# An MoE block on one core: AHEAD from 4 to 3, low parts and two roots from GpSimd to VectorE

**Trace summary.** One profiled execution on the slowest core, in us unless ns is written; L12 is line 12 of the kernel. 1 busy time (PEld: TensorE's weight loads), 2 busy tenths in 40 slices (PEclk: granted clock), 3 DMA queues, 4 the chain that ended last, 5 costly groups with the idle time before them and its releaser, 6 DMA issues.

```text
span 299.0 us, 6956 instructions
## 1 busy us (share of the span) xinstructions
PE 285.5 (95%) x2217; PEld 265.0 (89%) x2217; DVE 234.8 (79%) x675; ACT 203.7 (68%) x448; POOL 172.6 (58%) x174
## 2 busy tenths in 40 slices
PE   8999899999999999999999999999999999999971
PEld 8757678779999989999999999999999999998850
DVE  4998975869466749888989898989898989764493
ACT  3677678652222447899999999999989988864300
POOL 3568877777777704597555555555555555555330
PEclk9999999999999999999999999999999999999998
DMA  6915374111558721678787877777777877611797
GB/s 195 300 59 153 111 251 128 54 56 50 159 158 268 293 83 37 227 240 268 238 272 242 257 234 264 252 247 250 249 248 254 251 250 251 228 40 48 259 377 206
DMA packets 40532, 59.85 MB, mean 200 GB/s; under 512 B 5360, under 2 KB 24432, under 8 KB 40272
## 3 DMA queue, kind: packets, MB, share of 16 engines
q1 hardware_dynamic: 35696, 49.44, 53.2%
q0 software_dynamic: 4800, 9.97, 9.3%
HBM read 45.24 MB, written 15.17 MB: 202 GB/s over the span
## 4 chain that ended last, share of the span: by engine, by line
PE 53%; POOL 17%; DVE 9%; issue 9%; DMA 6%; ACT 3%; SPq 1%; POOLq 0%; DVEq 0%; ACTq 0%
PE bank L1260 19%; POOL slot_x L393 15%; PE bank L1036 10%; PE bank L1037 10%; PE bank L1038 10%; PE bank L1235 3%; DMA x_all<-in_x 2%; DMA wide<-result 2%; DVE x_all L1013 2%; POOL rstd L377 1%; DVE stats L658 1%; DMA result<-h_sb,wide 1%; POOL result L399 1%; DVE shift L668 1%; DMA slot_x<-wide,slot 1%
## 5 line engine op out<-in xcount | busy, mean ns | idle before, releaser
L399 POOL DMA_INDIRECT result<-h_sb,wide x86 | 85.3, 992 | 66.6 <-ACT h_sb L572 52.3
L1036 PE MATMUL bank<-xT_hi 128*128 128x256 f32 x258 | 83.0, 322 | 0.2 <-DVE xT_lo L949 0.2
L1260 PE MATMUL bank<-down,wide 128*128 128x128 f32 x516 | 78.4, 275 | 0.0
L393 POOL DMA_INDIRECT slot_x<-wide,slot x64 | 63.1, 986 | 21.3 <-issue 18.1
L566 ACT ACTIVATE gate_sb<-bank,down 128x256 f32<-128x256 f32 x129 | 61.3, 475 | 19.2 <-PE bank L1038 18.1
L1038 PE MATMUL bank<-xT_hi,xT_lo 128*128 128x256 f32 x258 | 72.7, 282 | 0.0
L1037 PE MATMUL bank<-xT_lo,xT_hi 128*128 128x256 f32 x258 | 72.5, 281 | 0.0
L1260 PEld LDWEIGHTS bank<-down,wide 128*128 128x128 f32 x516 | 68.2, 191 | 0.3 <-DVE wide L955 0.2
L955 DVE SCALAR_TENSOR_TENSOR wide<-bank,down,gate_sb 128x256 f32<-128x256 f32 x129 | 61.5, 477 | 3.5 <-ACT gate_sb L566 1.8
L1036 PEld LDWEIGHTS bank<-xT_hi 128*128 128x128 f32 x258 | 49.1, 190 | 0.6 <-DVE xT_lo L949 0.6
L1037 PEld LDWEIGHTS bank<-xT_lo,xT_hi 128*128 128x128 f32 x258 | 49.0, 190 | 0.0
(11 more groups left out here) (128 smaller groups left out, 492.4 us busy)
## 6 DMA issues: line engine op xcount, KB each, us to landing
up<-in_expert SPq DMA_DIRECT2D x43, 384.0 KB, 3.2
down<-in_expert SPq DMA_DIRECT2D x43, 259.0 KB, 3.9
wide<-slot_x SPq DMA_DIRECT2D x43, 132.0 KB
wide<-result SPq DMA_DIRECT2D x8, 512.0 KB, 8.1
out<-x_all SPq DMA_DIRECT2D x8, 256.0 KB, 3.4
slot_x<-in_pads SPq DMA_DIRECT2D x12, 132.0 KB
x_all<-in_x SPq DMA_DIRECT2D x3, 512.0 KB, 6.1
wide<-wide SPq DMA_DIRECT2D x3, 512.0 KB, 3.6
```

Of the source, the lines that this page charges most:

```text
L393: nc.gpsimd.indirect_dma_start(slot_x, bass.IndirectOffsetOnAxis(ap=slot[:, k, t:t + 1], axis=0), wide[k][:, t, :], None).then_inc(pushed[ ...
L399: nc.gpsimd.indirect_dma_start(result, bass.IndirectOffsetOnAxis(ap=xs_sb[j % ROW_RING][:, s, D:D + 1].bitcast(u32), axis=0), ys_sb[:, j % ...
L1036: mm(dst, w_high, x_high, start=True, stop=False)
L1260: last = mm(bank[u][:, s * D:(s + 1) * D], eact[:, u, c, s * P:(s + 1) * P], e2_sb[j % WEIGHT_RING][:, W_DOWN + c * D:W_DOWN + (c + 1) * D ...
```

**Timings so far.**

| | before |
|---|---|
| median of 3 runs | 299.88 us |
| the profiled execution's own time | 300.81 us |
| its span in the trace | 299.0 us |
| TensorE (PE) busy | 285.5 us (95%) |
| VectorE (DVE) busy | 234.8 us (79%) |
| ScalarE (ACT) busy | 203.7 us (68%) |
| GpSimd (POOL) busy | 172.6 us (58%) |
| granted TensorE clock, mean | 0.996 |
| chain that ended last | PE 53%, POOL 17%, DVE 9%, issue 9%, DMA 6% |

**Computes.**

```python
xn = layernorm(x)
# attention branch: linear attention with a causal mask, no softmax
q, k, v = mlp_q(xn), mlp_k(xn), mlp_v(xn)          # gelu(xn @ W1 + b1) @ W2 + b2, each 128 -> 128 -> 128
attn = layernorm((tril(q @ k.T) / scale) @ v) * ln_w + ln_b
# feed-forward branch
ys = geglu(xn @ Ws1 + bs1) @ Ws2 + bs2             # the shared expert, 128 -> 2*256 -> 128
logits = (xn @ Wr + br) / 1.5                      # 12 experts, the best 2 are taken, weights by softmax
yr = sum over the 2 chosen e of  w_e * (geglu(xn @ We1[e] + be1[e]) @ We2[e] + be2[e])   # 128 -> 2*384 -> 128
out = x + attn + ys + yr
```

**Patch.**

`AHEAD` goes from 4 to 3, so that one shared unit goes from the front of the expert tiles to behind them; the order of the last additions, loads and stores is adapted (GpSimd adds batches 1 and 4 instead of 1 and 5). The low parts of batches 0 and 1 go from GpSimd to VectorE. The roots of groups 3 and 4 go from GpSimd's `pow` to VectorE, as a guess by integer arithmetic and three Newton steps, 11 small instructions each, set between the instructions that choose the experts of another group (`choose_and_root`). GpSimd's loop of pushes then has no other work in it. `a_normal` goes by batch, and that of batch 2 stands before `place(0)`. Left out of the diff below: the buffers of the row parts `xsT` of the expert tiles now share a place with `w1_hi` and `w1_lo` instead of `xT_hi` and `xT_lo`, and `lnb_bs2` is made in place.

```diff
+GUESS = float(0x5F3759DF)
+ROOTS = 3
...
 UP_BANKS = (4, 5, 6, 7)
-AHEAD = 4
+AHEAD = 3
 PAIRS = ((6, 7), (0, 1), (4, 5))
...
 EARLIER = AHEAD + 2 * BATCH
-SUMMED = {2: EARLIER + 3, 3: EARLIER + 6, 4: EARLIER + 9, 6: EARLIER + 12, 7: EARLIER + 14}
-DOWN_FREE = {6: EARLIER + 1, 7: EARLIER + 4}
-POOL_SUMS = {1: EARLIER, 5: EARLIER + 4}
+SUMMED = {2: EARLIER + 4, 3: EARLIER + 7, 5: EARLIER + 10, 6: EARLIER + 13, 7: EARLIER + 15}
+DOWN_FREE = {5: EARLIER + 1, 6: EARLIER + 2, 7: EARLIER + 5}
+POOL_SUMS = {1: EARLIER, 4: EARLIER + 2}
 SUMS = (0,)
 SUM_BANK = 4
-LOADS = (1, 2, 3, 4, 5, 0, 6, 7)
-STORES = (2, 1, 3, 4, 6, 5, 0, 7)
+LOADS = (1, 2, 3, 4, 5, 6, 0, 7)
+STORES = (1, 2, 3, 4, 5, 6, 0, 7)
 C_ID = 0
...
                 nc.gpsimd.tensor_tensor(rstd[:, at], var_eps[:, at], half_neg[:, at], ALU.pow).then_inc(a_rstd, 1)
-            def a_low(b):
-                pool.wait_ge(a_hi, b + 1)
-                at = slice(b * SEQ, (b + 1) * SEQ)
-                nc.gpsimd.tensor_tensor(xT_lo[:, at], xnT[b], xT_hi[:, at].bitcast(fp32), ALU.subtract).then_inc(a_low_pool, 1)
             def push(g, k):
...
             a_root(1)
-            a_low(0)
             a_root(2)
-            a_low(1)
             pool.wait_ge(numbered, TOP)
-            push(0, 0)
-            a_root(3)
-            push(0, 1)
-            push(1, 0)
-            a_root(4)
-            push(1, 1)
-            for g in range(2, len(GROUPS)):
+            for g in range(len(GROUPS)):
                 push(g, 0)
...
                     act.wait_ge(a_lg, b - 3)
-                    if b < 6:
-                        act.wait_ge(a_low_pool, b - 3)
-                    else:
-                        act.wait_ge(a_lo, b - 5)
+                    act.wait_ge(a_lo, b - 3)
                 nc.scalar.activation(xnT[b], bank[4 + b % 2][:, :], ACT.Copy).then_inc(a_st, 1)
...
                 if m == 0:
+                    lean_of(0)
                     a_normal(2)
-                    lean_of(0)
                 if n < 2:
...
                 at = tiles_of(g)
-                dve.wait_ge(a_rstd, g + 1)
+                if g < ROOTS:
+                    dve.wait_ge(a_rstd, g + 1)
+                else:
+                    rooted()
                 nc.vector.scalar_tensor_tensor(shift[:, at], mean[:, at], -1.0, rstd[:, at], ALU.mult, ALU.mult).then_inc(a_shift, 1)
-            def a_normal(g):
-                for b in range(GROUPS[g][0], ready(g)):
-                    for t in range(b * TPB, b * TPB + 2):
-                        last = nc.vector.tensor_scalar(xn[:, t, :], x_all[:, t, :], mean[:, t:t + 1], rstd[:, t:t + 1],
-                                                       ALU.subtract, ALU.mult)
-                    last.then_inc(a_xn, 1)
+            def a_normal(b):
+                for t in range(b * TPB, b * TPB + 2):
+                    last = nc.vector.tensor_scalar(xn[:, t, :], x_all[:, t, :], mean[:, t:t + 1], rstd[:, t:t + 1],
+                                                   ALU.subtract, ALU.mult)
+                last.then_inc(a_xn, 1)
+            roots = [0]
+            def rooting(ins):
+                roots[0] += 1
+                ins.then_inc(r_root, 1)
+            def rooted():
+                dve.wait_ge(r_root, roots[0])
+            def root_half(g):
+                at = tiles_of(g)
+                dve.wait_ge(a_var, g + 1)
+                rooting(nc.vector.tensor_scalar(shift[:, at].bitcast(i32), var_eps[:, at].bitcast(i32), 1, None, ALU.arith_shift_right))
+            def root_guess(g):
+                at = tiles_of(g)
+                rooted()
+                rooting(nc.vector.tensor_scalar(rstd[:, at].bitcast(i32), shift[:, at].bitcast(i32), -1.0, GUESS, ALU.mult, ALU.add))
+            def root_square(g):
+                at = tiles_of(g)
+                rooted()
+                rooting(nc.vector.tensor_tensor(diff[:, at], rstd[:, at], rstd[:, at], ALU.mult))
+            def root_slope(g):
+                at = tiles_of(g)
+                rooted()
+                rooting(nc.vector.scalar_tensor_tensor(diff[:, at], diff[:, at], -0.5, var_eps[:, at], ALU.mult, ALU.mult))
+            def root_step(g):
+                at = tiles_of(g)
+                rooted()
+                rooting(nc.vector.scalar_tensor_tensor(rstd[:, at], diff[:, at], 1.5, rstd[:, at], ALU.add, ALU.mult))
             def a_low(b):
...
                 begun(last)
-            def choices(g):
+            def chosen(g):
                 q = Group(g)
...
                     last = nc.vector.tensor_tensor(q.et(q.choice[:, k, :]), q.expert_no, q.over_e(q.best_at[:, :, k]), ALU.is_equal)
-                step(last)
-                step(nc.vector.tensor_tensor(marks[g][:, :, 1:q.n + 1], q.et(q.choice[:, 0, :]), q.et(q.choice[:, 1, :]), ALU.add))
+                begun(last)
+            def marked(g):
+                q = Group(g)
+                settle()
+                begun(nc.vector.tensor_tensor(marks[g][:, :, 1:q.n + 1], q.et(q.choice[:, 0, :]), q.et(q.choice[:, 1, :]), ALU.add))
+            def counted(g):
+                q = Group(g)
+                settle()
                 nc.vector.tensor_tensor_scan(cum[g][:, :, :].rearrange("p e t -> p (e t)"), keep[GROUPS[g][1] - 1],
...
                 nc.vector.tensor_tensor(gap[:, q.at], q.best[:, :, 1], q.best[:, :, 0], ALU.subtract).then_inc(r_gap, 1)
+            def carried(g):
                 if g < LAST:
+                    q = Group(g)
                     dve.wait_ge(r_cum, g + 1)
...
                 best_places(g)
-                choices(g)
+                chosen(g)
+                marked(g)
+                counted(g)
+                carried(g)
+            def choose_and_root(g, other):
+                logits_out(g)
+                root_half(other)
+                best_values(g)
+                root_guess(other)
+                best_places(g)
+                root_square(other)
+                chosen(g)
+                root_slope(other)
+                marked(g)
+                root_step(other)
+                counted(g)
+                root_square(other)
+                carried(g)
+                root_slope(other)
+                root_step(other)
+                root_square(other)
+                root_slope(other)
+                root_step(other)
             def place(g):
...
             a_stats(2)
+            a_low(0)
             a_shifts(1)
...
             variance(tiles_of(2), a_step, 2, a_var)
-            choices(0)
+            chosen(0)
+            marked(0)
+            counted(0)
+            carried(0)
+            a_low(1)
             a_shifts(2)
+            a_normal(2)
             place(0)
             weights(0)
-            a_normal(2)
             a_stats(3)
+            a_normal(3)
             a_moments(3)
...
             values(0)
-            choose(1)
+            choose_and_root(1, 3)
             a_shifts(3)
-            a_normal(3)
+            a_normal(4)
+            a_normal(5)
             place(1)
...
             a_moments(4)
-            choose(2)
+            choose_and_root(2, 4)
             a_low(4)
...
             a_shifts(4)
-            a_normal(4)
+            a_normal(6)
+            a_normal(7)
             a_low(5)
...
             weights(2)
-            nc.vector.tensor_tensor(lnb_bs2[:, :], brow[:, R_LNB:R_LNB + D], brow[:, R_BS2:R_BS2 + D], ALU.add).then_inc(ln_bias, 1)
+            nc.vector.tensor_tensor(lnb_bs2, lnb_bs2, brow[:, R_BS2:R_BS2 + D], ALU.add).then_inc(ln_bias, 1)
             choose(3)
...
             add_shared(BATCH - 2)
-            add_experts(4)
+            add_experts(5)
             add_shared(BATCH - 1)
...
                 to, at = bank[m % 2][:, :], slice(b * SEQ, (b + 1) * SEQ)
-                if n == 0 and b < 2:
-                    pe.wait_ge(a_low_pool, b + 1)
-                elif n == 0:
-                    pe.wait_ge(a_lo, b - 1)
+                if n == 0:
+                    pe.wait_ge(a_lo, b + 1)
                 mm(to, w1_hi[:, n, :], xT_lo[:, at], start=False, stop=True).then_inc(b_h, 1)
...
                     ranks(2)
-                second(m)
                 if m == 0:
...
                     ranks(0)
+                second(m)
                 if n == 1 and b + 2 < BATCH:
```

More of the change, by code:

```diff
@@ L160, in block_kernel @@
         w1_sb = sb("w1_sb", [P, 3, D])
-        w1_hi, w1_lo = sb("w1_hi", [P, 3, D], fp32r), sb("w1_lo", [P, 3, D], fp32r)
+        parts_hi, parts_lo = sb("parts_hi", [P, 2 * SLOTS], fp32r), sb("parts_lo", [P, 2 * SLOTS], fp32r)
+        w1_hi, w1_lo = (parts[:, 0:3 * D].rearrange("p (n d) -> p n d", d=D) for parts in (parts_hi, parts_lo))
         w2_sb = sb("w2_sb", [P, 3, D])
@@ L174, in block_kernel @@
         qbias = sb("qbias", [P, 1])
-        lnb_bs2 = sb("lnb_bs2", [P, D])
+        lnb_bs2 = brow[:, R_LNB:R_LNB + D]
         half_neg, table_in = sb("half_neg", [P, TILES]), sb("table_in", [P, 1])
@@ L205, in block_kernel @@
```

(12 more changed lines are left out.)

**Forecast.** GpSimd's pushes before the first tile and VectorE's additions behind the last were taken to bound the kernel. Tiles about 1.5 us earlier against 1 to 2 us of tail summed to about zero: 299.6 us, range 297.6 to 301.6.

**Effect.** The kernel needs nearly the same time, 0.38% more.

| | before | after |
|---|---|---|
| median of 20 runs each, same chip | 300.19 us (299.10 to 301.34) | 301.50 us (300.32 to 302.40) |
| ratio after / before | | 1.0038, 95% interval 1.0026 to 1.0051 |
| span of the profiled execution | 299.0 us | 300.2 us |

Of the 20 runs after, nine took 300.3 to 300.9 us with a mean granted clock of 0.991 to 0.993, eight took 301.95 to 302.4 us with 0.987 or 0.988, and the profiled one (301.95 us, 0.987) is one of those eight.

What follows compares the result with a forecast made beforehand.

Steps and rivals of the forecast that it cites:

- the tiles start about 1.5 us earlier: Start of the expert tiles: claimed about 1.5 us earlier, the gain set against the time lost behind the tiles.
- The pushes: GpSimd's pushes ahead of the first tile: two roots of nearly 2 us each leave, chain gains about 1.5 us, not 4.
- these weights would stay where they are: Third group's weights on VectorE, before the pushes that start at 43.64 us: claimed unmoved, made only at 42.06 us.
- TensorE's front: TensorE ahead of the tiles: shorter by about 4.5 us, much of it becoming a wait for the table of tiles.
- The tail: Behind the tiles: one more unit before VectorE's additions, partly taken by idle room, costing an estimated 1 to 2 us.
- VectorE's old idle time of 2.68 us: Before VectorE's first addition at 282.81 us: 2.68 us of room, claimed to take part of the moved unit.
- slower way out: Whole kernel: weights later, pushes gain nothing, tail pays 2.5 us, for 302.3 us; chance of slower 0.18.

**Why the prediction was wrong.**

**The main cause.** The shared unit that went behind the expert tiles costs the kernel 1.4 to 2.0 us and wins nothing in front of them. Moved alone in the kernel before, it made the time 1.0050 of before (1.0035 to 1.0065), 1.5 us; put back alone in the changed kernel, it brought 1.0038 down to 0.9992 (0.9975 to 1.0009), 1.4 us; and with shorter roots on VectorE the kernel with the unit behind took 2.0 us more than the one with it in front. The rest of the change, roots and low parts on VectorE, is worth nothing that can be measured (0.9992); the low parts were not tried without the roots.

**The step that failed: "the tiles start about 1.5 us earlier".** In the profiled execution they start 0.54 us later (109.37 after 108.83). The forecast saw that the pushes' gain would be small and that much of the unit would turn into a wait; it still booked 1.5 us, and with that the sum came to about zero. Two things ate it.

- *The pushes.* The forecast let the third group's pushes start when their weights end, 43.64 - 42.06 = 1.58 us earlier. That these weights would stay where they are was right: 41.68 us after 41.76. But the push starts 0.80 us behind their end (42.72 after 41.92), so 0.92 us of it were left. The last push starts 0.69 us earlier, takes 0.77 us longer and ends no earlier, and the read-back of the rows starts 0.33 us later. GpSimd, free of two roots (1.70 and 1.97 us), stands still for 3.69 us in front of the third group. The reason is on VectorE: TensorE reached batch 4's last hidden product 1.63 us earlier than before, while VectorE, with 11 more instructions in that choice of experts (4.77 us for it after 3.83), had the low part that this product needs ready only 0.80 us earlier. TensorE idled 1.56 us instead of 0.74, ran at 0.50 of its clock until about 40 us, and so delivered batch 5 late, on which those weights stand in VectorE's order. The half clock is the smaller part of that: in an execution of the same head in which the clock stayed at 1.00, the weights came 0.73 us sooner behind that product, and GpSimd still stood for 2.97 us. With one Newton step in place of three, TensorE's wait and the fall were gone, the weights came at 39.69 us, the last push started at 100.56 and the tiles at 105.91. Moving the low part alone ahead did not do it: the next instruction in line became the late one, and the time was 1.0022 (1.0001 to 1.0043).
- *TensorE's front.* A unit is 4.52 us of TensorE. Ahead of the last down products before the attention TensorE is 3.71 us earlier than before (68.09 after 71.80); where the attention starts, behind the wait for the table of tiles, 0.40 us earlier (73.18 after 73.58); and behind the next unit's down products 1.33 us later (77.92 after 76.59). The wait of 3.14 us the forecast had named. What was missing is the half clock behind it, which is 1.73 us of this: those 16 down products took 3.02 us in the chain of waits, against 1.79 elsewhere in the same chain. The two took 5.04 us, more than the unit gave, and the head had lost 0.81 us before them, so that TensorE arrives at the tiles about 1.2 us later than before (109.37 after 108.21). Taking the wait for the table away did not help either: TensorE then stood 4.54 us in front of the first tile for the pushed rows, the clock fell in the first tiles, and the time was 1.0093 (1.0064 to 1.0123).

So two limits stand side by side in front of the tiles, and a gain in one shows only if the other moves as well. In the kernel before, TensorE already waited 0.62 us for the rows, so less work on it alone could win nothing; in the changed kernel TensorE itself arrives last. In the two kernels with the same roots on VectorE whose clock did not fall in the head, the tiles started at 107.90 us (without the wait for the table) and at 108.12 (with the low part earlier): 0.7 to 0.9 us earlier than before, so the 1.5 us were not reached there either.

**The tail was sized rightly.** The forecast had 1 to 2 us lost. From the start of the last tile's 12 down products to the end of the last addition it was 25.5 us before (294.14 - 268.64) and is 27.5 us now (296.68 - 269.14). The span shows 0.7 us of that (31.1 after 30.4 to its end): the last stores end 3.5 us behind the last addition instead of 4.9. The DMA engines' busy share was 0.99 to 1.02 from 294 to 297 us before and 0.01 to 0.76 from 295 to 298 now, which fits, but was not tested. Over all traces that stretch to the span's end takes 31.0 to 31.2 us in the five kernels with the unit behind the tiles and 29.3 to 30.4 in the three with it in front. VectorE's old idle time of 2.68 us in front of its additions hid part of the unit; the rest came straight onto the end.

**The other side.** The forecast's slower way out, in which the weights come later, the pushes gain nothing and the tail pays 2.5 us, was priced at 302.3 us. The outcome lies between that and the forecast: weights where they were, tail as forecast, start of the tiles late by 0.54 us. Measured is 301.5 us, 0.1 us inside the range of 297.6 to 301.6, but on the other side of no change than the forecast of 299.6.

**VectorE beside GpSimd.** VectorE's two additions of expert rows that overlap GpSimd's (286.99 us) take 2.88 us here, and the two behind GpSimd's last one (291.70) take 1.40. The Trainium skill states, in "GPSIMD Engine Reference", section "Key points", that the two engines share their way into SBUF and that VectorE instructions with two SBUF inputs contend with GpSimd; the trace agrees, with the numbers just given. It was so before the change too (2.67 us), so it makes no difference between the two kernels.

**What to carry to other kernels.**

Before moving work out of a stage, ask what else ends at the same instant: here pushed rows and TensorE met within 0.6 us, so that taking 4.5 us from one of them could win nothing. Work that fills a wait is free where it stands and costs its full time where it is put, unless there is a wait of that size at the new place, on every engine that the work uses. When an engine is relieved by moving small instructions to an in-order neighbour, look at what stands behind them in the neighbour's queue: 11 small instructions, which made one choice of experts on VectorE 0.94 us longer, made TensorE idle 1.56 us and its clock fall, and the weights that came late by that stopped the very engine they were to set free.

**What the runs showed of the hardware that was not expected.**

The granted clock fell to 0.50 behind a TensorE wait of only 1.56 us in the changed kernel, and stayed there until about 40 us. It isn't a matter of the wait's length alone: behind the same wait, 1.48 us, in the kernel without the wait for the table it stayed at 1.00, and so it did behind 1.68 us in the kernel with the earlier low part. In front of the attention it fell behind waits of 3.14, 3.25 and 3.13 us, and not behind one of 3.15 us. So a short wait's price can't be read from one execution; how the chip decides was not tried here.

The last push of the changed kernel took 1.73 us instead of 0.96. It started 0.05 us behind a subtraction of two tensors of 128x768 on VectorE; where the unit was moved alone a push that started 0.08 us behind the same subtraction took 1.69 us, and the rows came 0.6 us later. A push that was under way when that subtraction started took 0.95 or 0.96 us. That the one holds up the other is read from these times and was not tried.
